# A graph-attention kernel: the adjacency's second load issued from two queues

## The diff under test

For each tile of the second load, SyncE now issues only the two lower groups of 32 partitions; GpSimd issues the two upper ones, with semaphores of their own, after it has itself waited for the transpose that frees the buffer. In tiles 5 and 6 of a graph GpSimd does so ahead of its work on the norms, otherwise behind it. For the last of the 64 tiles SyncE issues all four. The transpose waits for both halves.

```diff
-        quad_in = [sem(f"quad_in{r}") for r in range(QUAD)]
+        quad_lower_in = [sem(f"quad_lower_in{r}") for r in range(QUAD)]
+        quad_upper_in = [sem(f"quad_upper_in{r}") for r in range(QUAD)]
+        quad_last_in = [sem(f"quad_last_in{r}") for r in range(QUAD)]
...
+        def load_quad(eng, m, groups, landed):
+            if m >= QUAD:
+                eng.wait_ge(adjt_ready, m - QUAD + 1)
+            j, c = m // T, m % T
+            first = c % HT * QN + c // HT * P
+            for q in groups:
+                eng.dma_start(adj_quad[q * S:(q + 1) * S, m % QUAD],
+                              adj[j, first:first + P, q * QN:(q + 1) * QN]
+                              .rearrange("(b r) k -> r b k", r=S)).then_inc(landed[m % QUAD], 16)
...
-            def load_quad(m):
-                j, c = m // T, m % T
-                first = c % HT * QN + c // HT * P
-                for q in (0, 2, 1, 3):
-                    sp.dma_start(adj_quad[q * S:(q + 1) * S, m % QUAD],
-                                 adj[j, first:first + P, q * QN:(q + 1) * QN]
-                                 .rearrange("(b r) k -> r b k", r=S)).then_inc(quad_in[m % QUAD], 16)
...
-            load_quad(0)
+            load_quad(sp, 0, (0, 1), quad_lower_in)
...
                     if k in (2, 3):
-                        load_quad(k - 1)
+                        load_quad(sp, k - 1, (0, 1), quad_lower_in)
                     for m in turns[k] if k < B * T else ():
                         if m + QUAD < B * T:
-                            sp.wait_ge(adjt_ready, m + 1)
-                            load_quad(m + QUAD)
+                            load_quad(sp, m + QUAD, (0, 1), quad_lower_in)
+                            if m + QUAD == B * T - 1:
+                                load_quad(sp, m + QUAD, (2, 3), quad_last_in)
...
+            def upper_quads(k):
+                if k in (0, 2, 3):
+                    load_quad(pool, max(k - 1, 0), (2, 3), quad_upper_in)
+                for m in turns[k]:
+                    if m + QUAD < B * T - 1:
+                        load_quad(pool, m + QUAD, (2, 3), quad_upper_in)
...
                 for i in range(T):
+                    if i in (5, 6):
+                        upper_quads(j * T + i)
...
+                    if i not in (5, 6):
+                        upper_quads(j * T + i)
...
             def transpose_adj(m):
                 half = m // HT
-                dve.wait_ge(quad_in[m % QUAD], (m // QUAD + 1) * Q * 16)
+                dve.wait_ge(quad_lower_in[m % QUAD], (m // QUAD + 1) * 2 * 16)
+                if m < B * T - 1:
+                    dve.wait_ge(quad_upper_in[m % QUAD], (m // QUAD + 1) * 2 * 16)
+                else:
+                    dve.wait_ge(quad_last_in[m % QUAD], 2 * 16)
```

## What the kernel has to compute

```python
def _L0_gnn_ref(x, adj, W_a, bias):
    Xp = jnp.einsum('bnf,fo->bno', x, W_a)
    A = jnp.einsum('bno,bmo->bnm', Xp, Xp)
    mag = jnp.linalg.norm(A, axis=2, keepdims=True)
    A = A / (mag * jnp.swapaxes(mag, 1, 2))
    e = jnp.where(A >= 0, A, NEG_SLOPE * A)
    att = jnp.where(adj > 0, e, MASK_VAL)
    att = jax.nn.softmax(att, axis=2)
    h = jnp.einsum('bnm,bmf->bnf', att, x) + bias
    return jax.nn.elu(h)

def _L1_gnn_ref(x, adj, weight, bias):
    support = jnp.einsum('bni,io->bno', x, weight)
    out = jnp.einsum('bnm,bmo->bno', adj, support)
    return out + bias

x = _layernorm(x + _L0_gnn_ref(x, adj, L0_gnn_W_a, L0_gnn_bias), axis=-1)
x = _layernorm(x + _L1_gnn_ref(x, adj, L1_gnn_weight, L1_gnn_bias), axis=-1)
```

## Baseline

| | |
|---|---|
| time, median of 3 runs | 454.54 us (453.62 to 454.72) |
| the profiled execution | 456.91 us, span 455.1 us |
| busy: PE / DVE / ACT / POOL | 412.3 / 382.1 / 249.7 / 104.1 us |
| SyncE's DMA queue | 89,712 packets, 87.92 MB, 80.0% of 16 engines |
| granted TensorE clock, mean | 0.976 |

### Its profile

One profiled execution on the slowest core, in us unless ns is written; L12 is line 12 of the kernel. 1 busy time (PEld: TensorE's weight loads), 2 busy tenths in 40 slices (PEclk: granted clock), 3 DMA queues, 4 the chain that ended last, 5 costly groups with the idle time before them and its releaser, 6 DMA issues.

```text
span 455.1 us, 13560 instructions
## 1 busy us (share of the span) xinstructions
PE 412.3 (91%) x5585; PEld 324.7 (71%) x5585; DVE 382.1 (84%) x856; ACT 249.7 (55%) x410; POOL 104.1 (23%) x161
## 2 busy tenths in 40 slices
PE   8698898899989999799988999899999999979972
PEld 7587786867967697767966588776978577657631
DVE  1478899988899998998898988997899979988823
ACT  2285655664546664566547655476646645426242
POOL 0202011311014411260112510252112710132162
PEclk9798999999999999999999999999999999989987
DMA  6959269995897769996999969997698559951311
GB/s 191 233 190 248 90 170 243 248 252 158 222 245 210 213 177 263 239 239 177 239 233 220 204 178 263 254 231 180 198 249 219 187 152 223 244 128 48 95 46 46
DMA packets 90749, 89.24 MB, mean 196 GB/s; under 512 B 8256, under 2 KB 82496, under 8 KB 90688
## 3 DMA queue, kind: packets, MB, share of 16 engines
q1 hardware_dynamic: 89712, 87.92, 80.0%
q10 hardware_dynamic: 976, 0.46, 0.4%
HBM read 84.15 MB, written 4.19 MB: 194 GB/s over the span
## 4 chain that ended last, share of the span: by engine, by line
PE 57%; DVE 27%; ACT 6%; issue 6%; POOL 1%; DMA 1%; SPq 0%; DVEq 0%; POOLq 0%
PE h_ps L399 17%; PE bank_u L413 15%; DVE masked L784 6%; DVE p_t L794 6%; DVE adj_t L805 5%; PE s_ps L369 3%; PE s_ps L376 3%; PE s_ps L375 3%; ACT score L571 3%; PE s_ps L379 3%; PE bank_e L320 2%; DVE masked L778 2%; PE bank_e L350 2%; DVE h L846 2%; PE bank_e L413 2%
## 5 line engine op out<-in xcount | busy, mean ns | idle before, releaser
L575 ACT ACTIVATE masked<-masked,neg_max 128x1024 f32<-128x1024 f32 x64 | 73.6, 1150 | 80.5 <-DVE neg_max L784 80.5
L399 PE MATMUL h_ps<-x_rep,p_t 32*128 32x129 f32 x3072 | 100.6, 276 | 7.2 <-issue 7.2
L413 PE MATMUL bank_u<-adj_t,x 128*128 128x512 f32 x224 | 102.1, 603 | 3.7 <-ACT x L598 3.4
L784 DVE CUSTOM_DVE_ANT_0 masked<-score,masked 128x1024 f32<-128x1024 f32 x64 | 80.0, 1250 | 29.2 <-ACT score L571 28.6
L399 PEld LDWEIGHTS h_ps<-x_rep,p_t 32*128 32x128 f32 x3072 | 92.4, 188 | 16.9 <-issue 15.5
L571 ACT ACTIVATE score<-s_ps 128x1024 f32<-128x1024 f32 x64 | 65.4, 1022 | 56.9 <-PE s_ps L379 44.0
L805 DVE STREAM_TRANSPOSE adj_t<-adj_quad 128x1024 f32<-128x1024 f32 x64 | 78.1, 1228 | 1.9 <-DMA adj_quad<-in_adj_dram 1.7
L794 DVE STREAM_TRANSPOSE p_t<-masked 128x1024 f32<-128x1024 f32 x64 | 77.7, 1214 | 0.6
L413 PEld LDWEIGHTS bank_u<-adj_t,x 128*128 128x128 f32 x224 | 41.7, 194 | 49.2 <-issue 44.4
L712 POOL TENSOR_SCALAR var_eps<-mv 128x4 f32<-128x4 f32 x32 | 9.5, 297 | 210.3 <-DVE mv L835 210.0
L778 DVE TENSOR_SCALAR masked<-adj_nat 128x1024 f32<-128x1024 f32 x64 | 44.0, 688 | 7.1 <-DMA adj_nat<-in_adj_dram 2.4
(11 more groups left out here) (100 smaller groups left out, 516.6 us busy)
## 6 DMA issues: line engine op xcount, KB each, us to landing
adj_nat<-in_adj_dram SPq DMA_DIRECT2D x64, 512.0 KB, 6.7
adj_quad<-in_adj_dram SPq DMA_DIRECT2D x256, 128.0 KB, 4.2
x_rep<-in_x_dram SPq DMA_DIRECT2D x96, 128.0 KB, 4.8
x_nat<-in_x_dram SPq DMA_DIRECT2D x30, 128.0 KB, 5.0
out_dram<-z SPq DMA_DIRECT2D x56, 64.0 KB, 1.8
out_dram<-x1b SPq DMA_DIRECT2D x6, 64.0 KB, 1.7
x_nat<-in_x_dram ACTq DMA_DIRECT2D x2, 128.0 KB, 3.2
b_sb<-in_L_gnn_bias_dram SPq DMA_DIRECT2D x2, 64.0 KB, 5.7
```

What stands on the lines that cost most here:

```text
L399: mm = pe.matmul(h_ps[:, a, 0:F + 1], p_t[group, half, (a + s) % Q * T + t, :], rows_x, start=(c == 0), stop=(c == C - 1))
L413: mm = pe.matmul(dst[:], x1[:, m, :], adj_t[:, (j * 2 + half) % RING, m, :], start=(m == 0), stop=(m == T - 1))
L575: nc.scalar.activation(masked[:, i % 2], masked[:, i % 2], ACT.Exp, scale=-1.0, bias=neg_max[:, j % 2, i:i + 1]).then_inc(exp_ready, 1)
L784: nc.vector.tensor_tensor_reduce(masked[:, i % 2], score[:, kept(i)], masked[:, i % 2], -1.0, TOP, ALU.add, ALU.min, neg_max[:, j % 2, i:i ...
```

## On the chip

The edit cost 2.2% of the run time.

The changed kernel takes 462.89 us (median of 4, 460.8 to 466.97) against 454.63 us (453.62 to 456.3) before: a ratio of 1.022, with a 95% interval of 1.017 to 1.027. It is slower. Medians here are over all executions, while each ratio and its interval leave out those that took over 1.5% longer than the fastest of their kernel, so a ratio is not always the quotient of two medians. The profiled execution of after took 460.8 us, the shortest of the four, and that of before 456.91 us, longer than all four timed ones; so the two traces show less than half of the loss, 3.9 of 8.3 us.

What follows compares the result with a forecast made beforehand. The prediction took TensorE and VectorE to hold the end in turns (chain of waits 57% PE, 27% DVE). From 454.5 us it subtracted 0.5 for shorter load waits and added nothing for GpSimd's issues: 454.0 us, range 451.0 to 459.0.

Steps and rivals of the forecast that it cites:

- The forecast's gain: VectorE's five waits for the adjacency's first load shrink by about half, 1.2 us; 0.5 us of it counted at the end.
- the 0.5 us that were counted: The gain at the kernel's end from VectorE's shorter first-load waits, since only part of VectorE's time lies on the chain.
- the 126 issues on GpSimd: Added issues following a transpose on an engine idle some 350 us, expected over before the next statistics; nothing counted on the path.
- the forecast's bounds: GpSimd's cost for the added issues: between 0.20 and 1.01 us each, 25 to 127 us in all.
- The prediction's opposite case: Issue pairs delay normalisation's GpSimd chain in three places, or VectorE as much: 6 us, about 460 us; slower by over 0.3%: 0.32.
- the gain's bound: VectorE's waits for the adjacency's first and second loads, 4.1 us: all that earlier transfers could return.

## Looking back

### Why the prediction was wrong

**The main cause.** The changed kernel took 462.89 us instead of 454.63, a ratio of 1.022, for two reasons, of which the runs do not tell the larger. The first is shown by taking it away and by making it alone: the new issues push a GpSimd addition of 2.4 us under a mask of VectorE, which then stands still, in six places. With the addition put ahead of the issues and all else of the change kept, the kernel took 458.9 us beside 453.7 (1.2% slower, interval 0.7 to 1.7%), so about 1%, give or take 0.7%, went with the collision; with the addition delayed alone, in the kernel before, it took 456.6 us beside 453.7 (0.64% slower, 0.29 to 0.98%). The second is the split itself, the second load's upper half moved through GpSimd's queue: the 1.2% that stay. With the groups regrouped as well it was 1.15% (460.8 us beside 454.7); with the addition first and most of the load of x left out 2.2% (462.1 us beside 453.0). By which of its effects the split costs this isn't shown.

**The forecast's gain was right in kind.** It said that SyncE's next first load is issued up to 0.87 us earlier, and that VectorE's 2.4 us of waits for it would shrink by half. In the traces the load is issued 6.2 us after the end of the mask that frees its buffer, in the mean, instead of 7.2, and the waits are 1.1 us. But the load also takes longer from issue to landing, 7.8 instead of 6.7 us in the median, and these waits were never where the time lay. Whether they gave back the 0.5 us that were counted can't be told beside a loss of 8.3.

**The step that failed: nothing was counted on the path for the 126 issues on GpSimd.** Their own price was inside the forecast's bounds (25 to 127 us; measured 72.1 us, 574 ns each), and GpSimd's norm chain was not held up: ScalarE waits 10.2 us for it, 10.0 before. What was not asked is what else the issues displace, and what moving half of the load through a second queue does. In place of nothing the runs show about 1% for the first and 1.2% for the second.

- *The order on GpSimd.* In tile 6 the issues, with their wait for the transpose, stand ahead of an addition of 2.4 us. Before, it ended 0.2 us ahead of VectorE's mask; now it runs into it. Six masks took 2.20 to 2.78 us instead of 0.69, 9.6 us in all. The prediction's opposite case named a hold on VectorE by the issues, beside a late norm chain, and gave about 460 us for either, with a chance of about a third for any slowdown. Neither took place as it said, so that its 460 us came near the measured 462.9 was luck: over an issue a mask took at most 0.75 us, and what held VectorE is what stands behind the issues. The rule behind this is in the Trainium skill, page "SBUF — State Buffer", section "Who interferes with whom": VectorE in a two-port mode, which the page says `tensor_scalar` can enter (the mask is one), and GpSimd share a port pair, and whoever starts second stands still until the first is done. By that rule, the trace agrees: addition from 151.60 to 153.96, mask from 152.33 to 154.53, with some 0.57 us of its 0.66 to 0.69 us left after the addition's end.
- *Busy time lost is not time lost.* With the addition delayed alone, six masks lost 6.7 us of VectorE's time, and the kernel only about 2.9 us (0.64%). VectorE catches up, because its next step waits for scores: in the changed kernel that wait is 25.7 us in all instead of 28.6, with the delay alone 25.0.
- *The second queue.* With the addition out of the way some 5 us stay. Parts of the change made alone, in the kernel before, cost less: GpSimd's issues with nearly no bytes 0.4% (interval 0 to 0.9%), the order 0, 1, 2, 3 of the groups on one queue 0.6% (0.15 to 1.0%). Restoring the alternation of the groups under the split gave nothing back, and ScalarE as second queue cost 0.9% (0.4 to 1.4%). In the traces of the four kernels with GpSimd's split TensorE stands still in the attention product for 9.2 to 10.3 us, in most others for 6.5 to 8.8 us, and the mean clock is 0.970 to 0.976 instead of 0.977 to 0.980. Behind one such stall, of 1.85 us in the changed kernel, the granted clock was at its lower level (1.2 of 2.4 GHz) for part of 299 to 303 us (0.62 and 0.53 in the two halves of that stretch), and the group of 83 matmuls took 4.22 us; in the kernel before, after 0.92 us of stall, it took 2.72 us. Every such stall of over 0.8 us ends 1.25 to 1.75 us after the end of a 16 KB packet of instructions: TensorE stands still until its next instructions are there.

**What stays open.** That the split makes those instructions late, and the clock low with them, is a match across kernels and not an experiment: the traced execution of the kernel with the order 0, 1, 2, 3 alone (461.44 us), without any split, had 9.5 us of stalls and a clock of 0.969 as well, and in the kernel before a lower clock goes with a longer time too (457.5 us in the mean at 0.973 or less, 451.6 us at 0.982 or more). Why a packet of instructions starts late isn't shown; crowding by the load of x is not the reason, since leaving out most of it changed nothing (453.1 beside 453.0 us) and left the split as slow (2.2%). Nor do the parts add up sharply: the intervals are as wide as the parts, and the two kernels with the addition first differ by 1% from each other with and without the load of x.

### What to carry to other kernels

Before an engine that looks idle is given transfers to issue, list what stands behind each issue in its program order, the wait that comes with it included, and see which instruction of another engine that work then meets; the gap of 0.2 us between this addition and this mask was a dependency that no semaphore tells of. Where all waits for transfers add up to 4 us of 455, splitting the transfers can win at most that, while it changes the arrival of everything else; here the unpriced side was twice the gain's bound. And where TensorE stands still with no releaser in the view, look for a packet of the instruction queue that ends just before it goes on; read the granted clock of every execution beside its time, but as a sign and not as a cause, since in an unchanged kernel too a lower clock goes with a longer time.

### What the runs showed of the hardware

- A transfer issued by GpSimd took it 552 to 759 ns for 128 KB in the changed kernel, and hardly held the mask: masks that met an issue took at most 0.75 us instead of 0.69. The other way round an issue can be held: with the addition first, four issues that began 0.25 us before a mask took 1.03 us instead of 0.55, which made the pair at 153.99 one of 1.58 us instead of 1.17.
- GpSimd's queue moved 16.52 MB in 6,048 packets (2.7 KB each), SyncE's 71.39 MB in 71,568 (1.0 KB each), at the same DMA time for each byte: 15.1% of 16 engines' span for 16.52 MB and 65.1% for 71.39 MB, 0.91% a MB both. Larger packets bought nothing here.
- TensorE's instructions come in packets of 16 KB, which take 1.2 us in the mean. In all eleven traces each of the 47 stalls of over 0.8 us in the attention product ends 1.25 to 1.75 us after such a packet has ended; they take 6.5 to 10.3 us of an execution with the shorter ones.
- The order in which four transfers to 32 partitions each are issued from one queue, 0, 1, 2, 3 instead of 0, 2, 1, 3, made the kernel 0.59% slower (0.15 to 1.02%). The Trainium skill's page "SBUF — State Buffer", section "Door 1: The DMA port swizzle", says that partitions 32 apart share a port and those 64 apart do not; by that, 0 and 1 in a row press on one half of the ports. The slower run fits it; no run here shows the ports themselves.
